# Four residual buffers; layer-norm work of three output tiles at the end of a batch pass

### What is the reference?

```python
# layer 1, d_inner 1024, 64 heads, chunks of 64 tokens
z, xBC, dt_raw = split(u @ in_proj_w.T)
x, B, C = split(silu(causal_conv4(xBC) + conv_b))
y = chunked_scan(x, softplus(dt_raw + dt_bias), -exp(A_log), B, C) + x * D
yg = y * silu(z)
yn = yg * rsqrt(mean(yg * yg) + 1e-5) * norm_weight
x1 = layernorm(u + yn @ out_proj_w.T)
# layer 2, weights dequantised from FP4
gate, up = split(x1 @ w_gu.T)
y = (silu(gate) * up) @ w_down.T
out = layernorm(x1 + y / sqrt(mean(y * y) + 1e-6))
```

### What does the change do?

`res`, the statistics and their semaphores get one entry for each of the four tiles. All four residuals are loaded at the start of a pass. `norm_tile` is split: `take_out` (PSUM to `res`) stays three slots behind the projection, while the statistics of tiles 0 to 2 and then their normalisations run in VectorE's tail, before tile 3. GpSimd's roots of these tiles stand in its tail behind the last sum of squares, and all four stores of x1 stand at the end of SyncE's pass.

```diff
@@ -63,7 +63,7 @@
 DT_PART = [1, 3, 7, 12, 16]
 DT_SLOT = {7: 0, 9: 1, 13: 2, 17: 3, 21: 4}
 SPLIT_SLOT = {1: (0, 1), 2: (2, 3)}
-NORM_AT, NORM_END = 3, 5
+NORM_AT = 3
 DEC = 352
 NEG = -1.0e30
 LOG1P = [2.0 / (2 * k + 1) for k in range(8)]
...
@@ -249,7 +249,7 @@
         bc = sb("bc", [P, 2, L])
         xs = sb("xs", [P, CT, L])
         zg = sb("zg", [P, CT, L])
-        res = sb("res", [P, 2, DM])
+        res = sb("res", [P, TT, DM])
         rhs_d = sb("rhs_d", [P, 2, NP, CH], BF16)
         lhs_d = sb("lhs_d", [P, 2, NG, 2 * CH], BF16)
         decay = sb("decay", [P, NG, CT, CH])
...
@@ -283,9 +283,9 @@
         utmp = sb("utmp", [P, 2])
         msv = sb("msv", [P, TT])
         rinv = sb("rinv", [P, TT])
-        bn = sb("bn", [P, 2, 6])
-        mv = sb("mv", [P, 2, 2])
-        rstd = sb("rstd", [P, 2])
+        bn = sb("bn", [P, TT, 6])
+        mv = sb("mv", [P, TT, 2])
+        rstd = sb("rstd", [P, TT])
         wmax = sb("wmax", [P, 2 * KT])
         scales_once = sb("scales_once", [P, ALL_SCALES], F16)
         shift = sb("shift", [P, 1], I32)
...
@@ -558,14 +558,14 @@
 
             def load_res(b, tt):
 
-                need(sp, x1_out[tt % 2], b * 32 + 16 * (tt // 2))
+                need(sp, x1_out[tt], b * 16)
                 settled(sp)
-                sp.dma_start(res[:, tt % 2, :], u_tok[bass.ds(b * L + tt * P, P), :]).then_inc(res_in[tt % 2], 16)
+                sp.dma_start(res[:, tt, :], u_tok[bass.ds(b * L + tt * P, P), :]).then_inc(res_in[tt], 16)
 
             def store_x1(b, tt):
                 sp.wait_ge(x1_done, b * TT + tt + 1)
                 settled(sp)
-                sp.dma_start(x1_dram[bass.ds(b * L + tt * P, P), :], res[:, tt % 2, :]).then_inc(x1_out[tt % 2], 16)
+                sp.dma_start(x1_dram[bass.ds(b * L + tt * P, P), :], res[:, tt, :]).then_inc(x1_out[tt], 16)
 
             def load_fw(b, k):
 
...
@@ -656,8 +656,8 @@
 
             def body(st):
                 b = st.scan
-                load_res(b, 0)
-                load_res(b, 1)
+                for tt in range(TT):
+                    load_res(b, tt)
                 load_fw(b, 0)
                 load_fw(b, 1)
                 for n in range(SLOTS):
...
@@ -679,12 +679,8 @@
                     for k, part in DECODE_AT[st.kind].get(n, []):
                         if part == 3:
                             next_fw(b, k)
-                    for tt in range(2):
-                        if f"o{tt}" in st.at(n - NORM_END - 1):
-                            store_x1(b, tt)
-                            load_res(b, tt + 2)
-                store_x1(b, 2)
-                store_x1(b, 3)
+                for tt in range(TT):
+                    store_x1(b, tt)
                 for k in DECODE_LATE[st.kind]:
                     next_fw(b, k)
 
...
@@ -1404,27 +1400,29 @@
                 need(dve, rinv_done, st.scan * TT)
                 v.tensor_scalar(msv[:, tt:tt + 1], src[:, 0:1], 1.0 / DI, 1e-5, ALU.mult, ALU.add).then_inc(free, 1)
 
-            def norm_tile(st, tt):
+            def take_out(st, tt):
 
                 b = st.scan
                 bk, _, full = st.bank(f"o{tt}")
-                i = tt % 2
-                ch = Chain(dve, ln_chain, 12, b)
-                ch.k = 3 * tt
                 dve.wait_ge(in_full[bk], full)
                 dve.wait_ge(rinv_done, b * TT + tt + 1)
-                dve.wait_ge(res_in[i], b * 32 + 16 * (tt // 2) + 16)
-                v.scalar_tensor_tensor(res[:, i, :], ps_in[bk][:, :], rinv[:, tt:tt + 1], res[:, i, :],
+                dve.wait_ge(res_in[tt], b * 16 + 16)
+                v.scalar_tensor_tensor(res[:, tt, :], ps_in[bk][:, :], rinv[:, tt:tt + 1], res[:, tt, :],
                                        ALU.mult, ALU.add).then_inc(in_free[bk], 1)
+
+            def norm_tile(st, tt):
+
+                bk, _, full = st.bank(f"o{tt}")
+                ch = Chain(dve, ln_chain, 12, st.scan)
+                ch.k = 3 * tt
                 dve.wait_ge(in_free[bk], full)
-                ch.step(v.bn_stats(bn[:, i, :], res[:, i, :]), settled)
-                ch.step(v.bn_aggr(mv[:, i, :], bn[:, i, :]))
-                v.tensor_scalar(mv[:, i, 1:2], mv[:, i, 1:2], 1e-5, None, ALU.add).then_inc(ln_chain, 1)
+                ch.step(v.bn_stats(bn[:, tt, :], res[:, tt, :]), settled)
+                ch.step(v.bn_aggr(mv[:, tt, :], bn[:, tt, :]))
+                v.tensor_scalar(mv[:, tt, 1:2], mv[:, tt, 1:2], 1e-5, None, ALU.add).then_inc(ln_chain, 1)
 
             def norm_tile_end(st, tt):
-                b, i = st.scan, tt % 2
-                dve.wait_ge(rstd_done, b * TT + tt + 1)
-                v.tensor_scalar(res[:, i, :], res[:, i, :], mv[:, i, 0:1], rstd[:, i:i + 1],
+                dve.wait_ge(rstd_done, st.scan * TT + tt + 1)
+                v.tensor_scalar(res[:, tt, :], res[:, tt, :], mv[:, tt, 0:1], rstd[:, tt:tt + 1],
                                 ALU.subtract, ALU.mult).then_inc(x1_done, 1)
 
             def use_in(st, slot, only=""):
...
@@ -1469,9 +1468,7 @@
                         use_in(st, n - 1)
                     for tt in range(TT - 1):
                         if f"o{tt}" in st.at(n - NORM_AT):
-                            norm_tile(st, tt)
-                        if f"o{tt}" in st.at(n - NORM_END):
-                            norm_tile_end(st, tt)
+                            take_out(st, tt)
                     if st.proj is not None:
                         if n == 5:
                             dt_first(st)
...
@@ -1492,7 +1489,10 @@
                     v.tensor_scalar(gs[:, :, FT:2 * FT], gs16[:, :, FT:2 * FT], up_factor, inv2[:, 1:2],
                                     ALU.mult, ALU.mult).then_inc(gs_done, 1)
                 use_in(st, SLOTS, "x")
-                norm_tile_end(st, TT - 2)
+                for tt in range(TT - 1):
+                    norm_tile(st, tt)
+                for tt in range(TT - 1):
+                    norm_tile_end(st, tt)
                 use_in(st, SLOTS, "o")
                 if st.proj is not None:
                     measure_u(b + 2)
...
@@ -1708,7 +1708,7 @@
 
             def ln_root(b, tt):
                 pool.wait_ge(ln_chain, b * 12 + 3 * tt + 3)
-                g_.tensor_tensor(rstd[:, tt % 2:tt % 2 + 1], mv[:, tt % 2, 1:2], half[:, :], ALU.pow).then_inc(rstd_done, 1)
+                g_.tensor_tensor(rstd[:, tt:tt + 1], mv[:, tt, 1:2], half[:, :], ALU.pow).then_inc(rstd_done, 1)
 
             def body(st):
                 b = st.scan
...
@@ -1730,11 +1730,10 @@
                     for tt in range(TT):
                         if n > 0 and f"q{tt}" in st.at(n - 1):
                             root(st, tt)
-                        if f"o{tt}" in st.at(n - NORM_AT - 1):
-                            ln_root(b, tt)
                 gate(st, NC - 1)
-                ln_root(b, TT - 2)
                 sum_squares(b, NC - 1)
+                for tt in range(TT - 1):
+                    ln_root(b, tt)
                 root(st, TT - 1)
                 ln_root(b, TT - 1)
                 if st.proj is not None:
```

More of the change, by code:

```diff
@@ L366, in build @@
         u_in = sem("u_in")
-        res_in = [sem("res_in0"), sem("res_in1")]
+        res_in = [sem(f"res_in{tt}") for tt in range(TT)]
         rq_in = [sem("rq_in0"), sem("rq_in1")]
@@ L374, in build @@
         parts_out = sem("parts_out")
-        x1_out = [sem("x1_out0"), sem("x1_out1")]
+        x1_out = [sem(f"x1_out{tt}") for tt in range(TT)]
         fw_in = [sem("fw_in0"), sem("fw_in1")]
@@ L648, in ahead @@
                 if n == 2 + W_STEPS:
-                    for k in range(2):
-                        sp.wait_ge(x1_out[k], 32)
+                    for tt in range(TT):
+                        sp.wait_ge(x1_out[tt], 16)
                     load_xa(0)
@@ L718, in _ @@
             body(Stage("last", nb - 1))
-            for k in range(2):
-                sp.wait_ge(x1_out[k], nb * 32)
+            for tt in range(TT):
+                sp.wait_ge(x1_out[tt], nb * 16)
             def load_xr(f, tt):
@@ L1216, in ffn @@
                         if p.first and m == 1:
-                            for k in range(2):
-                                act.wait_ge(x1_out[k], nb * 32)
+                            for tt in range(TT):
+                                act.wait_ge(x1_out[tt], nb * 16)
                         silu(p, m)
@@ L1440, in use_in @@
                             mean_square(st, TT - 1)
+                            take_out(st, TT - 1)
                             norm_tile(st, TT - 1)
```

### Where does the old version spend its time?

One profiled execution on the slowest core, in us unless ns is written; L12 is line 12 of the kernel. 1 busy time (PEld: TensorE's weight loads), 2 busy tenths in 40 slices (PEclk: granted clock), 3 DMA queues, 4 the chain that ended last, 5 costly groups with the idle time before them and its releaser, 6 DMA issues. The chain is left out here.

```text
span 1894.7 us, 36975 instructions
## 1 busy us (share of the span) xinstructions
PE 1689.6 (89%) x11168; PEld 841.3 (44%) x11168; DVE 1388.5 (73%) x2200; ACT 933.2 (49%) x1647; POOL 991.4 (52%) x1031
## 2 busy tenths in 40 slices
PE   2698899889899889988989988887899999999998
PEld 1244445434444444543544444454344444444443
DVE  6859758858857875985885787685777777777775
ACT  3463364344435236435443523532776666666662
POOL 0036426525625643652562554374676776767774
PEclk9899899898899889989989988988999999999999
DMA  6111141132014014113202401642011111101111
GB/s 214 49 41 34 37 101 37 29 65 72 26 49 107 26 37 100 43 25 76 60 28 54 100 26 42 158 119 36 28 45 57 34 46 57 56 28 51 34 34 56
DMA packets 214679, 109.66 MB, mean 58 GB/s; under 512 B 133796, under 2 KB 185696, under 8 KB 214496
## 3 DMA queue, kind: packets, MB, share of 16 engines
q1 hardware_dynamic: 214496, 107.37, 21.5%
HBM read 80.57 MB, written 26.76 MB: 57 GB/s over the span
## 5 line engine op out<-in xcount | busy, mean ns | idle before, releaser
L772 PE MATMUL ps_in<-u_hi,w_hi 128*128 128x512 f16 (+1 forms) x608 | 246.7, 406 | 79.7 <-DVE u_lo L1259 32.6
L1077 ACT ACTIVATE decay<-ps_d 128x512 f32<-128x512 f32 x256 | 150.4, 592 | 331.3 <-PE ps_d L830 291.1
L794 PE MATMUL ps_in<-w_out,zg 128*128 128x512 f32 x512 | 254.4, 654 | 22.3 <-DVE pre L1272 22.2
L1359 DVE TENSOR_TENSOR mix<-decay,gb 128x512 f32<-128x512 f32 x256 | 223.7, 879 | 60.2 <-ACT gb L1064 23.8
L1665 POOL TENSOR_TENSOR xend<-xpad,decay 128x256 f32<-128x256 f32 x256 | 184.2, 737 | 146.1 <-PE ps_yo L865 113.9
L772 PE MATMUL ps_in<-u_lo,w_hi 128*128 128x512 f16 (+1 forms) x608 | 245.8, 404 | 0.0
L772 PE MATMUL ps_in<-u_hi,w_lo 128*128 128x512 f16 (+1 forms) x608 | 245.3, 404 | 0.0
L1272 DVE SCALAR_TENSOR_TENSOR pre<-ps_in,cws,pre 128x511 f32<-128x511 f32 (+2 forms) x240 | 179.1, 747 | 41.4 <-ACT pre L1016 35.6
L1758 POOL TENSOR_TENSOR gate_sum<-gate_sum,gate_part 128x512 f32<-128x512 f32 x88 | 142.2, 1616 | 103.4 <-DVE gate_part L1586 103.2
L794 PEld LDWEIGHTS ps_in<-w_out,zg 128*128 128x128 f32 x512 | 104.7, 210 | 173.4 <-issue 170.7
L1016 ACT ACTIVATE pre<-ps_in,cb,cws 128x512 f32<-128x512 f32 x80 | 62.2, 778 | 211.9 <-PE ps_in L772 211.8
(11 more groups left out here) (181 smaller groups left out, 3760.0 us busy)
## 6 DMA issues: line engine op xcount, KB each, us to landing
ebc<-e_dram SPq DMA_DIRECT2D x256, 64.0 KB, 2.6
u<-u_t SPq DMA_DIRECT2D x9, 1024.0 KB, 5.1
res<-u_tok SPq DMA_DIRECT2D x32, 256.0 KB, 2.7
x_dram<-res SPq DMA_DIRECT2D x32, 256.0 KB, 2.0
xa<-x_dram SPq DMA_DIRECT2D x8, 1024.0 KB, 5.8
xr<-x_dram SPq DMA_DIRECT2D x32, 256.0 KB, 2.7
out<-xr SPq DMA_DIRECT2D x32, 256.0 KB, 2.0
fw_words<-gu_words SPq DMA_DIRECT2D x32, 176.0 KB, 2.6
```

The lines of the kernel that those rows point to most:

```text
L772: last = mm(ps_in[bk][0:m, :], w[:, k, col:col + m], u[:, k, :], start=(k == 0 and j == 0), stop=(k == KT - 1 and j == 2))
L794: last = mm(ps_in[bk][:, :], zg[:, k, tt * P:(tt + 1) * P], w_out[:, k, :], start=(k == 0), stop=(k == CT - 1))
L1077: ac(decay[:, n % NG, :, :].rearrange("p a b -> p (a b)"), ps_d[n % 2][:, :], ACT.Exp).then_inc(e_done, 1)
L1359: v.tensor_tensor(mix[:, n % NG, :, :], decay[:, n % NG, :, :], gb[:, c % 2, 0:CH].unsqueeze(1).broadcast_to([P, CT, CH]), ALU.mult).then_ ...
```

### How fast was the old version?

| what | value |
|---|---|
| time, median of 3 runs | 1892.75 us (1892.32 to 1896.9) |
| profiled execution: own time | 1896.46 us |
| profiled execution: span in the profile | 1894.7 us |
| PE (TensorE) busy | 1689.6 us, 89% |
| DVE (VectorE) busy | 1388.5 us, 73% |
| ACT (ScalarE) busy | 933.2 us, 49% |
| POOL (GpSimd) busy | 991.4 us, 52% |
| mean granted TensorE clock | 0.933 |
| DMA | 109.66 MB, mean 58 GB/s |

### What did the forecast say?

The prediction took TensorE to set the pace at about 156 us a batch pass, with VectorE mattering only where TensorE waits; eight passes times 0 to 0.5 us, taken as 2 us of gain, gave 1890.5 us, range 1880 to 1898.

### Faster or slower?

New time over old: 0.9845, so faster.

The changed kernel takes 1863.86 us (median, 1862.49 to 1864.69) against 1892.53 us before; ratio 0.9845, interval 0.9832 to 0.9858. It is 28.7 us faster. The forecast was 1890.5 us in a range of 1880 to 1898: missed.

What follows compares the result with a forecast made beforehand.

Steps and rivals of the forecast that it cites:

- I don't expect the first to shrink: TensorE's 1.74 us mid-pass wait for yoff stays; freed VectorE time becomes waiting for ScalarE, yoff moves 0.1 us or so.
- its sum: Over the whole kernel: eight passes times 0 to 0.5 us give 0 to 4 us of gain, 2 taken.
- strongest way to faster: Mid-pass: the 3.0 us of yoff and pre waits vanish in each of seven passes, giving 1872 us.
- the work added in VectorE's tail: Three statistics (3 x 1.2 us) and normalisations of 0.54 us fit VectorE's 6.89 us idle time, margin 1.5 us; costs nothing.
- TensorE's wait for xpad: Mid-pass, after the first two output tiles: this 3.75 us TensorE wait stands behind ScalarE's work.

### Why was the prediction wrong?

**Main cause.** The change lets TensorE keep its full clock at one place in the steady passes where it used to lose it. Before, TensorE waited 1.74 us for yoff (the state's part of the scan output, made by VectorE) and 1.25 us for pre (VectorE's convolution input); its granted clock fell to 0.50 there, and the output projection of tile 1 took 9.14 us. With the change the first wait is gone, the clock stays at 1.00, and it takes 7.11 us. A steady pass (the second to the seventh) goes from 157.0 to 153.6 us (3.2 to 3.7 us from pass to pass); the six of them bring 20.7 us and the first pass 0.3 us. The last pass up to the feed-forward layer brings 10 us more in the two profiles; there the wait for y fell from 2.40 to 0.71 us and the one for xt_lo from 3.94 to 2.64 us, but its length varies by several us between profiles of kernels with equal times, so this part is less sure and its cause isn't separated. With three extra matmuls put into the wait and nothing else changed, the kernel before took 1871.5 us, 21 us less, at a yoff as late as ever.

**The step that failed: "I don't expect the first to shrink".** The forecast held that the yoff wait of 1.74 us would stay, since the mix in front of yoff (VectorE's product with ScalarE's decay) had waited 0.30 us for ScalarE; so its sum had 0 to 0.5 us of gain a pass, where 3.4 us were measured. That was a misread releaser. By the order of the code the mix of a group waits for the decay of its own group, and counted from the start of the pass that is the first row below, done 8.9 us before the mix began at 647.35; the decay that ended just then, the second row, was for the third mix after it. ScalarE in the kernel before:

```profile
637.87 0.60 ACT L1077 ACTIVATE decay<-ps_d 128x512 f32<-128x512 f32 x1 [1.58 <-POOL xend L1665]
...
646.56 0.60 ACT L1077 ACTIVATE decay<-ps_d 128x512 f32<-128x512 f32 x1
```

With the change the mix begins 1.3 us before ScalarE starts that second decay, and again has 0.30 us of idle time in front, attributed to VectorE's own dtb. So the 0.30 us was VectorE's own gap and yoff was bound by VectorE's queue: from tile 0's take-out to yoff that engine was idle for 0.46 us of 12.8. yoff came 2.08 us earlier.

**Not in the sum at all: the clock.** The forecast set 3.0 us of vanished waits in each of seven passes as its strongest way to faster, 1872 us. That came near the length of the passes by luck: the waits fell by only 1.2 us a pass (the pre wait grew from 1.25 to 1.77 us), TensorE's busy time fell by 2.3 us through the clock, and the 1.2 us were not needed for the result, as the extra matmuls reached the same 153.6 us with the projection starting 2.1 us later. The slow projection of 9.14 us stood in the rows beside another of 7.12 us for the same 16 matmuls, and the forecast did not ask why.

**Which part of the change acts.** Tile 0's layer norm out of the middle is nearly all of it: with it and tile 2's statistics in the tail the kernel took 1867.9 us. Tile 1's instead of tile 0's gave 1888.9 us, four buffers with the old order 1894.3 us, and the normalisations without the statistics 1892.8 us, although yoff came 0.68 us earlier there: the two waits still added to 3.0 us and the clock still fell.

**How 2.08 us came about.** It is not the 3.4 us of tile 0's work. The 2.23 us of its normalisation (0.54 us in the tail) were mostly a stall beside state_d, a long GpSimd instruction (641.09 to 643.54 us); with the change a step of the dt computation stalls there instead (2.11 us, 1.15 before). What counts is that two dt steps, 0.85 and 1.15 us, get done ahead of the stall's end rather than behind it; the stall also ends 0.7 us earlier in the pass, and what is left behind it takes 0.6 us longer. Three added statistics instructions (1.86 us) moved yoff by 0.46 us only. The Trainium skill, page "SBUF — State Buffer", section "SBUF: two separate sides", says that VectorE and GpSimd share one port pair, locked for a whole instruction, against VectorE instructions with two SBUF inputs or in a two-port mode. The trace agrees: the dt step with two SBUF inputs took 2.11 us beside state_d and ended 0.27 us after it, the statistics with one input 0.6 us each.

**What was right.** The forecast let the work added in VectorE's tail cost nothing, and it costs nothing: statistics, roots and three normalisations (1.61 us, 0.54 each) end 2.43 us before the mean square can start, 1.5 us were forecast. TensorE's wait for xpad, a copy by ScalarE, stayed at 3.75 us as forecast.

**Open.** How much idle time the clock bears was not pinned down, and its length alone does not decide. Waits for yoff and pre together, and the fall, in the six steady passes: 3.0 us, fell in all (before, and with only the normalisations deferred); 2.7 us, fell in one of six (with six statistics instructions added); 2.25 us and 1.8 us, in none. But in the first pass of the changed kernel the clock fell after the single wait of 1.71 us:

```profile
180.13 8.80 PE L790 MATMUL ps_in<-w_out,zg 128*128 128x512 f32 x16 [1.71 <-DVE pre L1268]
```

That pass gained only 0.3 us, though its yoff wait of 1.48 us was gone. With one statistics instruction added, its waits were as long (1.70 us) and the clock stayed (7.11 us for the projection). Nor do the runs show why steady passes come out at 153.6 us whether the projection starts 87.1, 87.6, 88.1 or 89.2 us into them. The Trainium skill, page "TensorE: Matmul & The Clock Gate", section "What's actually happening", says that the clock is gated to half or full by how busy TensorE has been recently. The run with added matmuls agrees: more busy time in the same place, clock 1.00 instead of 0.50.

### What carries over to other kernels?

Where TensorE waits, compare the same matmuls before and after the wait: 9.14 against 7.12 us for 16 of them said here that the wait cost more than its length. Removing the first of two waits, or filling it with throwaway matmuls, returned the clock; making it 0.66 us shorter did not, as the second grew by the same. Before trusting a releaser with a gap of a few tenths of a us, count in the code which instance is waited for and whether it ended long before. Work on VectorE beside a long GpSimd instruction was nearly free here (1.86 us of statistics delayed yoff by 0.46 us) or took four times its length (a normalisation, 2.23 instead of 0.54 us), so its length in the trace isn't what moving it returns.

### What was not expected of the hardware?

- Adding work to the bottleneck engine made the kernel faster: three matmuls a pass in a 1.74 us wait (TensorE's busy time in the 4 us around it went from 2.22 to 4.00 us), 21 us gained.
- Steady pass times come in two values, 153.6 and about 157 us, and one run had both for the same instructions: an advance of yoff by 0.68 us without the clock gave 0, a delay of 0.46 us with the clock kept left the pass at 153.60 us.
- The same place in the first pass lost the clock after a single wait of 1.71 us, and kept it after 1.70 us in another run.
